# Weights held and tokens streamed in the quantize stage, its turned tokens kept on chip for the qkv stage

## The edit

- Quantize stage, product: the weights are the standing operand, in five chunks of 128 columns (the fourth and fifth overlap), and 273 tokens move; ten matmuls for a sample in place of eighteen. The chunks lie in PSUM as two parts, three banks and two banks, and DVE reduces each part with one instruction. Output channels now lie on partitions, so the maxima of q, k and v are put together at the end from five columns.
- Quantize stage, tokens: ACT does the scaling with the rounding constant (`enlarge`), DVE only the subtraction. PE's order for a sample is `products(b, 0)`, `turn(b + 2)`, `products(b, 1)`; DVE's is `maxima(b, 0)`, `quantize(b + 2)`, `maxima(b, 1)`.
- The turned tokens of all samples stay in SBUF (`YT`, 128x2x32x274 bf16); the store to `YQ` and the load from it are gone. ACT fills their second half's spare partitions with zeros and ones in the block of `scales`. The expert weights `a1` and `a2` get their place in SBUF only after the product stage; their loads stay where they were.
- Qkv stage: ACT scales the two full value tiles (128x384) as well, DVE only the left one.
- Both loops over samples are written out.

The diff, cut to its core: what it takes out is left out, as it stands in the code of the kernel before.

```diff
@@ -866,9 +869,20 @@
                 pool.wait_ge(mx_ready, 1)
                 pool.partition_all_reduce(gx[:, :], mx[:, :], 128, RMAX).then_inc(gx_ready, 1)
+            @block.scalar
+            def _(act):
+                act.wait_ge(fill_set, 2)
+                act.activation(C["YT"][D2:128, 1, :, :].rearrange("c b n -> c (b n)"),
+                               C["half"][D2:128, 0:1].to_broadcast([128 - D2, B * NE]), ACT.Identity, scale=0.0,
+                               bias=fill[D2:128, 0:1]).then_inc(filled, 1)
             @block.vector
             def _(v):
                 chain = Chain(v, vchain)
+                v.memset(fill[:, :], 0.0).then_inc(fill_set, 1)
+                v.wait_ge(fill_set, 1)
+                v.memset(fill[D2:D2 + 3, :], 1.0).then_inc(fill_set, 1)
...
@@ -899,149 +913,132 @@
     NT = N // 3
     PAD = NT + 1
...
         m = Mem(nc, ctx, "qz")
         yt = m.sb("yt", [NT, 2, 3, D])
...
+        rounding = m.sb("rounding", [128, 1])
+        tile_max = m.sb("tile_max", [128, B, 5])
+        run_max = m.sb("run_max", [128, 5])
...
             @block.sync
             def _(sp):
...
+                for b in range(B):
+                    if b >= 2:
+                        sp.wait_ge(big_done, b - 1)
+                    sp.dma_start(yt[:, b % 2, :, :].rearrange("p i d -> p (i d)"),
+                                 T["Y"].rearrange("(r i) d -> r (i d)", i=3)[b * NT:(b + 1) * NT, :]
+                                 ).then_inc(y_loaded[b % 2], 16)
...
+            @block.scalar
+            def _(act):
+                isx = act.alloc_register("scale_y")
+                act.reg_load(isx, sc[0:1, ISX:ISX + 1].bitcast(U32))
+                act.preload_act_table(ACT.Identity)
+                act.wait_ge(const_set, 1)
+                def enlarge(b):
+                    act.wait_ge(y_loaded[b % 2], 16 * (b // 2 + 1))
+                    if b >= 2:
+                        act.wait_ge(yq_ready, b - 1)
+                    act.activation(big[:, b % 2, :, :], yt[:, b % 2, :, :], ACT.Identity, scale=isx, bias=rounding[0:NT, 0:1]
+                                   ).then_inc(big_done, 1)
+                def take(b):
+                    act.wait_ge(turned, b + 1)
+                    for k in range(2):
+                        K = (128, D2)[k]
+                        ins = act.activation(YT[0:K, k, b, 0:N].rearrange("c (p i) -> c i p", i=3),
+                                             pt[b % 2][0:K, k, :, 0:NT], ACT.Copy)
+                    ins.then_inc(yT_ready, 1)
+                for b in range(2):
+                    enlarge(b)
+                for b in range(B):
+                    take(b)
+                    if b + 2 < B:
+                        enlarge(b + 2)
...
+                def quantize(b):
+                    v.wait_ge(big_done, b + 1)
+                    if b >= 2:
+                        v.wait_ge(turned, b - 1)
+                    v.tensor_scalar(yq[:, b % 2, :, :], big[:, b % 2, :, :], ROUND, None, ALU.subtract).then_inc(yq_ready, 1)
+                def maxima(b, h):
+                    v.wait_ge(product[h], b + 1)
+                    v.tensor_reduce(tile_max[:, b, PARTS[h]], pj[:, PARTS[h], 0:N], AX.X, ALU.max, apply_absolute_value=True
+                                    ).then_inc(reduced[h], 1)
+                for b in range(2):
+                    quantize(b)
+                for b in range(B):
+                    maxima(b, 0)
+                    if b + 2 < B:
+                        quantize(b + 2)
+                    maxima(b, 1)
+                v.wait_ge(reduced[0], B)
+                v.wait_ge(reduced[1], B)
+                chain(v.tensor_reduce(run_max[:, :], tile_max[:, :, :].rearrange("p b c -> p c b"), AX.X, ALU.max))
+                v.tensor_copy(C["qkvmax"][D2:128, 0:1], run_max[D2:128, 0:1])
+                v.tensor_tensor(C["qkvmax"][0:D2, 0:1], run_max[0:D2, 0:1], run_max[0:D2, 1:2], ALU.max)
+                v.tensor_copy(C["qkvmax"][0:D2, 1:2], run_max[0:D2, 2:3])
+                v.tensor_tensor(C["qkvmax"][D2:128, 1:2], run_max[D2:128, 1:2], run_max[D2:128, 2:3], ALU.max)
+                v.tensor_tensor(C["qkvmax"][:, 2:3], run_max[:, 3:4], run_max[:, 4:5], ALU.max)
...
             @block.tensor
             def _(pe):
...
+                def turn(b):
+                    pe.wait_ge(yq_ready, b + 1)
+                    if b >= 2:
+                        pe.wait_ge(yT_ready, b - 1)
                     for k in range(2):
                         K = (128, D2)[k]
...
+                    ins.then_inc(turned, 1)
+                def products(b, h):
+                    if h == 0:
+                        pe.wait_ge(yT_ready, b + 1)
+                    pe.wait_ge(reduced[h], b)
+                    for c in range(5)[PARTS[h]]:
+                        for k in range(2):
+                            ins = pe.matmul(pj[:, c, 0:N], wint[:, k, CHUNKS[c]:CHUNKS[c] + 128], YT[:, k, b, 0:N],
+                                            start=(k == 0), stop=(k == 1))
+                    ins.then_inc(product[h], 1)
+                for b in range(2):
+                    turn(b)
+                for b in range(B):
+                    products(b, 0)
+                    if b + 2 < B:
+                        turn(b + 2)
+                    products(b, 1)
...
                 sp.dma_start(kround[:, :], T["kround"]).then_inc(k_loaded, 16)
...
+                for b in range(B):
+                    s = b % 2
+                    sp.wait_ge(k_ready, b + 1)
...
                 pool.memset(yL[:, :, :, :, :], 0.0).then_inc(const_set, 1)
...
+                pool.wait_ge(const_set, 3)
+                for b in range(B):
+                    if b >= 2:
+                        pool.wait_ge(v_mm, b - 1)
+                    pool_copy(pool, yL[:, b % 2, :, :, 0:L], YT[:, :, b, 256:N].unsqueeze(2).to_broadcast([128, 2, 4, L]),
+                              C["one"][:, :]).then_inc(left_ready, 1)
...
+                act.wait_ge(const_set, 3)
+                for b in range(B):
+                    s = b % 2
+                    act.wait_ge(q_mm, b + 1)
+                    if b >= 2:
+                        act.wait_ge(q_ready, b - 1)
+                    act.activation(qkb[:, s, 0, :, 0:N], ps[:, 0:3, 0:N], ACT.Identity, scale=aq, bias=rounding[:, 0:1]
+                                   ).then_inc(q_out, 1)
+                    act.wait_ge(k_mm, b + 1)
+                    if b >= 2:
+                        act.wait_ge(k_ready, b - 1)
+                    act.activation(qkb[:, s, 1, :, 0:N], ps[:, 3:6, 0:N], ACT.Identity, scale=ak, bias=rounding[:, 0:1]
+                                   ).then_inc(k_out, 1)
+                    act.wait_ge(v_mm, b + 1)
+                    if b >= 2:
+                        act.wait_ge(v_ready, b - 1)
+                    act.activation(vb[:, s, 0:2, :], ps[:, 6, 0:2 * D].rearrange("p (t d) -> p t d", t=2), ACT.Identity,
+                                   scale=av, bias=rounding[:, 0:1]).then_inc(full_out, 1)
...
+                for b in range(B):
+                    s = b % 2
+                    v.wait_ge(q_out, b + 1)
+                    if b >= 2:
+                        v.wait_ge(qk_stored[s], 16 * (b // 2))
+                    v.tensor_scalar(qko[:, s, 0, :, :].rearrange("p g n -> p (g n)"),
+                                    qkb[:, s, 0, :, :].rearrange("p g n -> p (g n)"), ROUND, None, ALU.subtract
+                                    ).then_inc(q_ready, 1)
+                    v.wait_ge(k_out, b + 1)
+                    v.tensor_scalar(qko[:, s, 1, :, :].rearrange("p g n -> p (g n)"),
+                                    qkb[:, s, 1, :, :].rearrange("p g n -> p (g n)"), kround[:, 0:1], None, ALU.subtract
+                                    ).then_inc(k_ready, 1)
+                    v.wait_ge(v_mm, b + 1)
+                    v.tensor_scalar(vb[:, s, 2, :], ps[:, 7, 0:D], sc[:, AQKV + 2:AQKV + 3], ROUND, ALU.mult, ALU.add
+                                    ).then_inc(left_out, 1)
+                    v.wait_ge(full_out, b + 1)
+                    v.wait_ge(left_out, b + 1)
+                    if b >= 2:
+                        v.wait_ge(v_stored[s], 16 * (b // 2))
+                    v.tensor_scalar(vo[:, s, :, :], vb[:, s, :, :], ROUND, None, ALU.subtract).then_inc(v_ready, 1)
...
+                                ins = pe.matmul(ps[:, 3 * a + g, 0:N],
+                                                wqk[:, k, 12 * a + 4 * g:12 * a + 4 * g + 4, :].rearrange("c j n -> c (j n)"),
+                                                YT[:, k, b, 0:N], start=(k == 0), stop=(k == 1))
+                        ins.then_inc(mm, 1)
+                    pe.wait_ge(full_out, b)
+                    pe.wait_ge(left_out, b)
+                    pe.wait_ge(left_ready, b + 1)
+                    for t in range(3):
+                        for k in range(2):
```

(132 more changed lines are left out.)

32 lines of the change are left out of this document (removed).

## The program it belongs to

```python
def fake_quant(x, bits=8):
    qmax = 2.0 ** (bits - 1) - 1.0
    scale = jnp.maximum(jnp.max(jnp.abs(x)) / qmax, 1e-08)      # one scale for the whole tensor
    q = jnp.clip(jnp.round(x / scale), -qmax - 1.0, qmax) * scale
    return x + jax.lax.stop_gradient(q - x)
...
qkv = fake_quant(x) @ fake_quant(w_qkv) + b_qkv
q, k, v = ...
attn = jnp.einsum('bhnd,bhmd->bhnm', fake_quant(q), fake_quant(k))
...
out = jnp.einsum('bhnm,bhmd->bhnd', attn, fake_quant(v))
```

## Baseline

| | |
|---|---|
| time, median of 3 | 2127.92 us |
| profiled execution: its own time, span | 2124.34 us, 2122.5 us |
| quantize stage, first to last matmul | about 815 to 941.5 us |
| qkv stage, first matmul to last store | about 950 to 1048 us |
| busy over the span: PE, DVE, ACT, POOL | 72%, 72%, 57%, 18% |
| 860 to 880 us (quantize): PE, DVE, ACT busy of 20 us, granted clock, DMA share | 13.33, 16.14, 5.47, 0.84, 0.31 |
| 1000 to 1020 us (qkv): the same | 15.43, 18.17, 12.43, 1.00, 0.76 |
| 1100 to 1120 us (row stage behind them): the same | 9.23, 18.61, 20.00, 0.50, 0.07 |

### Its profile

The page is one execution under the profiler, slowest core; times in us unless marked ns, Lnnn a source line. Parts: engine busy times, 40 slices in busy tenths (PEclk is TensorE's granted clock), DMA queues, the critical chain, the costliest instruction groups (busy, mean ns, idle before and its releaser), DMA issues. The chain is left out here.

```text
span 2122.5 us, 38199 instructions
## 1 busy us (share of the span) xinstructions
PE 1527.6 (72%) x10869; PEld 1144.6 (54%) x10869; DVE 1531.2 (72%) x3460; ACT 1203.2 (57%) x3150; POOL 379.0 (18%) x701
## 2 busy tenths in 40 slices
PE   4888378888888844657544444442899986999968
PEld 3888367777777733545311111110555555888858
DVE  3788634655555656868899999998888885888841
ACT  2354223333322302226599999996899984777741
POOL 6011100000000010001111111114466650111100
PEclk9898668888888966889855555555899997999986
DMA  8565400000000002227611111111233326222210
GB/s 175 135 188 163 140 4 1 9 9 9 0 9 9 9 19 78 79 77 222 197 32 32 32 32 39 32 32 33 81 102 97 99 83 193 74 73 73 73 31 3
DMA packets 101623, 147.43 MB, mean 69 GB/s; under 512 B 14399, under 2 KB 83986, under 8 KB 101336
## 3 DMA queue, kind: packets, MB, share of 16 engines
q1 hardware_dynamic: 99440, 144.74, 24.1%
q0 software_dynamic: 1536, 1.90, 0.5%
q10 hardware_dynamic: 608, 0.31, 0.1%
HBM read 97.72 MB, written 49.17 MB: 69 GB/s over the span
## 5 line engine op out<-in xcount | busy, mean ns | idle before, releaser
L1354 ACT ACTIVATE rw_ps<-rw_ps,rw_nb 128x273 f32<-128x273 f32 x864 | 405.6, 924 | 5.3 <-DVE rw_nb L1337 5.3
L1354 ACT ACTIVATION_READ_ACCUMULATOR rw_ps<-rw_ps,rw_nb 128x1 f32 x864 | 391.0, 671 | 0.0
L1334 DVE TENSOR_REDUCE rw_nm<-rw_ps 128x2 f32<-128x546 f32 x448 | 313.5, 700 | 12.6 <-PE rw_ps L1311 7.1
L1311 PE MATMUL rw_ps<-rw_qk 32*128 32x273 bf16 x768 | 155.3, 404 | 198.1 <-ACT rw_ps L1354 186.8
L1643 ACT ACTIVATE pr_e<-pr_ps 128x819 f32<-128x819 f32 x288 | 234.0, 854 | 35.3 <-PE pr_ps L1587 26.5
L1311 PEld LDWEIGHTS rw_ps<-rw_qk 32*128 32x128 bf16 x768 | 39.6, 100 | 313.8 <-ACT rw_ps L1354 290.3
L1719 DVE TENSOR_SCALAR pr_p<-pr_e 128x822 bf16<-128x822 f32 x288 | 174.5, 648 | 26.8 <-ACT pr_e L1643 15.8
L307 PE MATMUL im_psx<-im_weff,im_xt 120*128 120x193 f32 x784 | 145.0, 351 | 8.2 <-DMA im_xt<-in_xcol 7.1
L1587 PE MATMUL pr_ps<-pr_q,pr_k 128*128 128x273 bf16 x768 | 140.1, 285 | 11.7 <-DMA pr_q<-kept_QK 11.2
L307 PEld LDWEIGHTS im_psx<-im_weff,im_xt 120*128 120x128 f32 x784 | 143.1, 207 | 8.9 <-DMA im_xt<-in_xcol 7.3
L2026 PE MATMUL out_ps<-fin_w2h,out_hh 128*112 128x192 f16 x468 | 116.0, 248 | 6.2 <-DVE out_hl L2152 6.2
(11 more groups left out here) (372 smaller groups left out, 3647.9 us busy)
## 6 DMA issues: line engine op xcount, KB each, us to landing
im_xt<-in_xcol SPq DMA_DIRECT2D x49, 480.0 KB, 9.5
kept_QK<-qk_qko SPq DMA_DIRECT2D x32, 411.0 KB, 2.7
rw_qk<-kept_QK SPq DMA_DIRECT2D x32, 411.0 KB, 3.3
pr_k<-kept_QK SPq DMA_DIRECT2D x128, 51.4 KB, 1.8
pr_q<-kept_QK SPq DMA_DIRECT2D x32, 205.5 KB, 2.5
qz_yt<-kept_Y SPq DMA_DIRECT2D x32, 204.8 KB
out_hin<-kept_H SPq DMA_DIRECT2D x26, 252.0 KB, 3.1
out<-out_out SPq DMA_DIRECT2D x26, 252.0 KB
```

The lines of the kernel that those rows point to most:

```text
L1311: ins = pe.matmul(ps[:, bank + c, 0:N], qk[r, s, 0, g, t * 128:(t + 1) * 128], qk[r, s, 1, g, 0:N], start=True, stop=True)
L1334: v.tensor_reduce(nm[:, s, at], ps[:, bank:bank + w, 0:N], AX.X, ALU.max, negate=True).then_inc(maxed, 1)
L1354: ins = act.activation(ps[:, bank + c, 0:N], ps[:, bank + c, 0:N], ACT.Exp, bias=nb[:, s, i:i + 1], scale=alpha, accum_out=zz[:, s, i:i + 1])
```

## Forecast, written ahead of the run

It took a ring of PE and DVE waits, with the clock low half the time, to bound the new quantize stage. Quantize +10, qkv -11.5 and boundary -4.5 gave -6 us, rounded to 2121 us, range 2101 to 2146.

## Measured

| | before | after |
|---|---|---|
| time, median | 2127.95 us (2126.46 to 2128.92, 4 runs) | 2098.34 us (2093.89 to 2106.43, 4 runs) |
| profiled execution: time, span | 2124.34, 2122.5 us | 2106.43, 2104.7 us |

The changed kernel's four runs lie 12.5 us apart, the earlier one's 2.5 us. The profiled execution is the slowest of the four, so the profiles show only 17.8 us of the difference.

What follows compares the result with a forecast made beforehand.

Steps and rivals of the forecast that it cites:

- the term for the quantize stage: Quantize stage: 4.3 us a sample with the clock low half the time, making the stage about 10 us longer.
- the ring of waits: Quantize stage: part-one product, maxima, quantize of sample b+2, turn, part-two product form a closed ring, 3.8 us at full clock.
- The term for the start of the qkv stage: Boundary between quantize and qkv stages: the first load and last store gone give 4 to 5 us less.
- what bound the qkv stage: Qkv stage before: DVE busy 18.17 of 20 us; 0.61 us of its work a sample goes to ACT.
- three terms: Whole kernel: quantize stage +10 us, qkv stage -11.5 us, boundary -4.5 us.
- Step 1: Quantize stage: the new order closes a ring of PE and DVE waits, 3.8 us a sample at full clock.
- the term for the handoffs from engine to engine: Quantize stage ring: handoffs between engines cost 0.45 us a round, by estimate.
- Step 2: Quantize stage before the change: a sample takes 4.0 us, from 120 weight loads in 20 us at clock 0.84.
- Step 3: Quantize stage: 1.2 GHz costs some 1.2 us more a sample; low half the time, 4.3 us a sample.
- Step 4: Qkv stage: DVE work moved to ACT and token loads gone, 2.5 us a sample instead of 2.8, 10 to 12 less.
- Step 5: Boundary between the stages: dropping the first load and the last store gives 4 to 5 us less.

## Review

### Why the prediction was wrong

The prediction was 2121 us, a gain of 7 us (its terms sum to 6), with a range down to 2101 us; measured were 2098.34 us, 29.6 us faster. The step that failed most is the term for the quantize stage. It was forecast to get 10 us longer, and in the profile it got 8.6 us shorter (130.5 to 121.9 us), because the ring of waits had been priced 0.5 us a sample too high and the clock was low for eight or nine rounds of 32, not for half of them. The term for the start of the qkv stage failed the other way: 4 to 5 us less were forecast, and it got 1.8 us longer. The ring itself, and what bound the qkv stage, were read rightly. That the sign of the total came out right is partly luck, as two of the three terms had the wrong sign.

**The main cause of the outcome.** The qkv stage behind its start is 14.2 us shorter (94.2 to 80.0 us), and this is the largest part. With the scaling of the full value tiles put back on DVE it took 88.1 us (the kernel 2109.07 us), so 8.1 us of the 14.2 are that scaling's move to ACT. The quantize stage is 8.6 us shorter in the changed kernel's slowest run, and 12.5 and 12.7 us shorter in two other profiles with the same quantize stage (118.0 and 117.8 us). Much of that needs no new product: the kernel before with its loops written out took 2116.27 us, 10.9 us less, of which the turns of the loop explain 6 us. Old product, kept tokens, written-out loops and the changed qkv stage together took 2104.0 us, 20.8 us under the kernel before that ran beside it (2124.82 us), with the quantize stage at 124.1 us, 6.4 us shorter than before. The new product with standing weights adds about 6 us to that, which the intervals (0.9883 to 0.9913, and 0.9841 to 0.9899) don't quite separate from nothing. The parts were measured each from one side and differ by some us from one execution to the next, so that they add up is a fit, not a proof.

**Step 1: the ring in the quantize stage (expected 3.8 us a round at the full clock; found 3.28 us).** The mechanism was right: PE's turn waits for DVE's quantize, which stands behind the three-bank maxima, and the product waits behind the turn. With quantize moved ahead of the maxima a sample went from 3.28 to 2.30 us, 31 us in 32 samples, and the kernel from 2098.34 to 2064.15 us. Wrong was the term for the handoffs from engine to engine, 0.45 us a round by an estimate that no row supported; the measured ring has no room for it. The instructions of a round, six transposes 0.54, ten matmuls 1.34, maxima of 819 elements 1.01, quantize 0.45 us, sum to 3.34 us, more than the 3.28 us that it takes: matmuls start under the last transposes, and the maxima start 0.04 us behind the modelled end of the product. 0.5 us too much in 32 rounds are 16 us, the largest single error of the prediction.

**Step 2: what a sample cost before (4.0 us), and the loops (no price of their own).** At the full clock a pair of samples took 7.31 us before (from 827.89 to 835.20 us), of which 0.40 us was the turn of the loop on DVE, the bounding engine; written out, a pair took 6.91 us. The 4.0 us were a mean from the profile and held the turns and the stretches at the low clock (the stage's 130.5 us are 4.08 us a sample), while the ring was summed without turns. So the missing price didn't move the forecast much, but it hid where the gain would come from: at the full clock the old product written out takes 3.46 us a sample and the ring 3.28 us, 0.18 us less. The other 5 of the 10.9 us went along with a clock that stayed at 2.4 GHz from 832 to 912 us, where it had averaged 0.84 from 860 to 880 us before. That the loops caused the drops isn't shown: with the old product on the kept tokens, also written out, the clock averaged 0.59 from 860 to 880 us.

**Step 3: the clock in the new stage (expected low half of the time, about +0.5 us a sample).** The profile shows the low clock from the first matmul at 816.6 us to about 857 us and then never again in this stage, with PE busy 11.20 of 20 us at the full clock. A round at the low clock takes 4.65 us, 1.37 us more; the estimate of 1.2 us was near. The low stretch costs about 11 us where it is that long, against the 16 us forecast; six more matmuls a sample in PE's idle time, in eight samples, ended it at 824.5 us, and the kernel took 2090.5 us.

**Step 4: the qkv stage (expected 10 to 12 us less; found 14.2 us less behind its start).** DVE was the bound, 18.17 of 20 us, and ACT is it now, 19.40 of 20 us with 2.48 us of work a sample; 2.5 us a sample was forecast, and 2.3 us is what the steady stretch shows, as instructions overlap at their ends. With the value tiles back on DVE the same stretch lasts 88.1 us for 80.0 us, and 94.2 us before: 8.1 us of the 14.2 are ACT's taking over. The other 6.1 us are put down to the tokens that no longer come from DRAM, as writing out the loops alone left this stretch at 95.5 us; no run shows it by itself.

**Step 5: the boundary (expected 4 to 5 us less; found 1.8 us more).** The first matmul of the stage did come 4.4 us sooner behind the last maxima (3.1 us for 7.5 us). But the value product needs a copy on POOL, which came 10.3 us after POOL's fill, and PE stood still for 8.46 us; from the last maxima to the first value matmul it took 14.5 us, 12.7 us before. Before, POOL was late too, but PE itself had to wait for the loads of the tokens until 950.17 us, so that only 2.32 us of its idle time stood ahead of the value product. Moving 1.4 MB of weight loads out of the way took 3.2 us off the stop, and the same loads then cost as much in the middle of the stage (2101.57 us). Why POOL is still 7 us late is open.

### What to carry to other kernels

Price a loop's turn by the gap on the engine that bounds it: here it was 0.40 us at each of 15 turns, 6 us, and the kernel got 10.9 us faster without them, the rest going along with the clock. When a pipeline is reordered, write down the ring of waits and then sum its pieces from rows, with no extra for handoffs unless a row shows the gap; then ask which single instruction could leave the ring, as moving one 0.45 us instruction ahead of a 1.0 us one was worth more (34 us) than the whole change (29.6 us). When a load before a stage is removed, look for the next engine that starts late, since it takes the gain.

### What the runs showed that was not expected

- The same ring ran at 1.2 GHz for the 40 us from the first matmul on and at 2.4 GHz for the 75 us behind that, in one execution, and the length of the low stretch differs by execution: it ended at 857 us in the changed kernel's profile, and by 844 us in those with the value tiles on DVE and with the weights' loads later, which have the same quantize stage. That is a likely source of the 12.5 us between its runs; with the low stretch cut short by more PE work they still lay 6.5 us apart.
- PE work that nobody needs made the kernel 7.8 us faster.
- POOL's first copy in the qkv stage starts 6.9 to 10.3 us after its fill in every profile, the kernel before included, with "issue" as the only reason.
